# Attention tail of a four-layer graph kernel: one-hot picks in 16 bits, sums over heads on TensorE

## The edit

1. The one-hots are bfloat16. Both index lists come as bfloat16 through one transfer, and one compare makes both. `z` of the first tile and the left terms are cut into three bfloat16 parts that add up to the float32 value (`thirds_of`), and every pick is three bfloat16 products into one PSUM region.
2. The left terms are found in three portions of tiles (0 to 7, 8 to 16, 17 to 24), each in two halves of the edges. Four of the six `find` calls are put between steps of the GCN products (`FINDS`), the last two stay in the tail.
3. `right` moves ahead of `turn_h(23)`. The far rows are picked into two PSUM banks in turn (`pick_z`) and ScalarE copies them to SBUF (`far_out`); seven of the thirteen pairs are picked before the weights, the others between the sums (`LATER`).
4. The sum over heads is four float32 products with the identity per group (`sum_heads`); VectorE adds their PSUM result to the residual (`add_far`).

```diff
+    PARTS = ((0, 8), (8, 17), (17, TILES))
+    SUMS = (4, 0)
+    FINDS = [(6, 10), (6, 34), (10, 30), (11, 6)]
+    LATER = [(7,), (8, 9), (10, 11), (12,), (), (), ()]
...
+        def pick_thirds(out, hot, parts):
+
+            for n, part in enumerate(parts):
+                last = pe.matmul(out, hot, part, start=(n == 0), stop=(n == 2))
+            return last
+
+        def find(n, bank, free):
+
+            part, half = divmod(n, 2)
+            a, b = PARTS[part]
+            pe.wait_ge(T["halves"], part + 1)
+            pe.wait_ge(T["hot"], 1)
+            pe.wait_ge(*free)
+            w = HEADS * (b - a)
+            for t in range(13 * half, min(13 * half + 13, TILES)):
+                at = w * (t - 13 * half)
+                last = pick_thirds(k.ps[0:P, bank, at:at + w].rearrange("p (h t) -> p h t", t=b - a), equal(t), [x[:, :, a:b] for x in left_third])
+            last.then_inc(T["found"], 1)
...
+                last = pick_thirds(k.ps[0:P, 1, HEADS * t:HEADS * (t + 1)], chosen(t), [x[:, FEAT:FEAT + HEADS] for x in z_third])
...
+        def pick_z(f):
+
+            pe.wait_ge(*((T["copied"], f - 1) if f >= 2 else (C["copied"], NP - 1) if f else (C["read"], TILES - 1)))
             for t in range(2 * f, min(2 * f + 2, TILES)):
...
+                last = pick_thirds(k.ps[0:P, 3 if f % 2 else 5, FEAT * (t % 2):FEAT * (t % 2 + 1)], chosen(t), [x[:, 0:FEAT] for x in z_third])
             last.then_inc(T["far"], 1)
+
+        def sum_heads(n):
+
+            t0, t1 = QUADS[n]
+            pe.wait_ge(T["weighed"], n + 1)
+            if t1 - t0 > 2:
+                pe.wait_ge(T["scaled"], n + 1)
+            pe.wait_ge(*((T["done"], n - 1) if n >= 2 else (C["turned_out"], TILES) if n else (C["read"], TILES)))
+            for h in range(HEADS):
+                last = pe.matmul(k.ps[0:P, SUMS[n % 2], 0:DH * (t1 - t0)].rearrange("p (t c) -> p t c", c=DH), k.ident[:, 0:P],
+                                 scaled[n % 2][:, 0:t1 - t0, DH * h:DH * (h + 1)], start=(h == 0), stop=(h == HEADS - 1))
+            last.then_inc(T["summed"], 1)
...
+                if (p, u) in FINDS:
+                    n = FINDS.index((p, u))
+                    find(n, 7, (T["picked"], n) if n else (G["read"], TILES))
         dense_c(TILES - 1)
+        right()
         turn_h(TILES - 2)
+        pick_z(0)
         dense_z(TILES - 2)
-        right()
-        pe.wait_ge(C["z"], FIRST)
-        find(0, 1)
-        find(1, 3)
-        pe.wait_ge(C["read"], TILES - 1)
-        find(2, 5)
+        pick_z(1)
         turn_h(TILES - 1)
         dense_z(TILES - 1)
-        pe.wait_ge(C["z"], TILES - 1)
-        find(3, 7)
-        pe.wait_ge(C["turned_out"], TILES)
-        find(4, 0)
-        pe.wait_ge(C["z"], TILES)
-        pe.wait_ge(T["picked"], 2)
-        find_last(3)
-        for f in range((TILES + 1) // 2):
-            gather_z(f)
+        pick_z(2)
+        find(4, 7, (T["picked"], 4))
+        find(5, 2, (C["copied"], NP - 2))
+        for f in range(3, 7):
+            pick_z(f)
+        for n in range(len(QUADS)):
+            sum_heads(n)
+            for f in LATER[n]:
+                pick_z(f)
...
+        def far_out(f):
+
+            t1 = min(2 * f + 2, TILES)
+            act.wait_ge(T["far"], f + 1)
+            s.copy(far_z[:, 2 * f:t1, :], k.ps[0:P, 3 if f % 2 else 5, 0:FEAT * (t1 - 2 * f)].rearrange("p (t c) -> p t c", c=FEAT)
+                   ).then_inc(T["copied"], 1)
+
+        far_out(0)
+        far_out(1)
         rest(TILES - 1)
+        for f in range(2, 7):
+            far_out(f)
...
+                act.wait_ge(T["copied"], 2 * n + 2)
                 if n >= 2:
-                    act.wait_ge(T["done"], n - 1)
+                    act.wait_ge(T["summed"], n - 1)
                 for t in range(t0 + 2, t1):
                     for h in range(HEADS):
-                        last = s.activation(scaled[n % 2][:, t - t0, DH * h:DH * (h + 1)],
-                                            k.ps[0:P, FAR[(2 * n + 1) % len(FAR)], FEAT * (t % 2) + DH * h:FEAT * (t % 2) + DH * (h + 1)], ACT.Copy,
+                        last = s.activation(scaled[n % 2][:, t - t0, DH * h:DH * (h + 1)], far_z[:, t, DH * h:DH * (h + 1)], ACT.Copy,
                                             scale=al[:, t, h:h + 1])
                 last.then_inc(T["scaled"], 1)
+            for f in LATER[n]:
+                far_out(f)
...
+        def thirds_of(parts, rest, x, ready):
+
+            own.link(v.tensor_copy(parts[0], x))
+            own.link(v.tensor_tensor(rest, x, parts[0], ALU.subtract))
+            own.link(v.tensor_copy(parts[1], rest))
+            v.tensor_tensor(parts[2], rest, parts[1], ALU.subtract).then_inc(ready, 1)
...
+        def halves(a, b):
+
+            dve.wait_ge(C["z"], b)
+            thirds_of([x[:, :, a:b] for x in left_third], rest_left[:, :, a:b], left[:, :, a:b], T["halves"])
...
+            if i in (9, 18):
+                halves(*PARTS[i // 10])
+            if i in (10, 11, 19, 20):
+                pick((10, 11, 19, 20).index(i), 7)
...
+        def weigh(n):
+            t0, two = QUADS[n][0], min(2, QUADS[n][1] - QUADS[n][0])
+            dve.wait_ge(T["copied"], 2 * n + 1)
+            if n >= 2:
+                dve.wait_ge(T["summed"], n - 1)
+            v.tensor_tensor(scaled[n % 2][:, 0:two, :].rearrange("p t (h c) -> p t h c", h=HEADS),
+                            far_z[:, t0:t0 + two, :].rearrange("p t (h c) -> p t h c", h=HEADS),
                             a[:, t0:t0 + two, :].unsqueeze(3).to_broadcast([P, two, HEADS, DH]), ALU.mult).then_inc(T["weighed"], 1)
-            dve.wait_ge(T["weighed"], n + 1)
-            if N > 2:
-                dve.wait_ge(T["scaled"], n + 1)
-            own.link(v.tensor_tensor(both[:, :, 0:2 * DH], both[:, :, 0:2 * DH], both[:, :, 2 * DH:4 * DH], ALU.add))
-            own.link(v.tensor_tensor(both[:, :, 0:DH], both[:, :, 0:DH], both[:, :, DH:2 * DH], ALU.add))
-            v.tensor_tensor(x.rearrange("p t (h c) -> p t h c", h=HEADS), x.rearrange("p t (h c) -> p t h c", h=HEADS),
-                            both[:, :, 0:DH].unsqueeze(2).to_broadcast([P, N, HEADS, DH]), ALU.add).then_inc(T["done"], 1)
+
+        def add_far(n):
+            t0, t1 = QUADS[n]
+            x = k.x3[:, t0:t1, :].rearrange("p t (h c) -> p t h c", h=HEADS)
+            dve.wait_ge(T["summed"], n + 1)
+            v.tensor_tensor(x, x, k.ps[0:P, SUMS[n % 2], 0:DH * (t1 - t0)].rearrange("p (t c) -> p t c", c=DH)
+                            .unsqueeze(2).to_broadcast([P, t1 - t0, HEADS, DH]), ALU.add).then_inc(T["done"], 1)
+
+        weigh(0)
+        weigh(1)
+        for n in range(len(QUADS)):
+            add_far(n)
+            if n + 2 < len(QUADS):
+                weigh(n + 2)
```

More of the change, by code:

```diff
@@ L524, in main @@
     QUADS = [(t, min(t + 4, TILES)) for t in range(0, TILES, 4)]
-    FIRST = TILES - 4
-    FAR = (4, 1, 5, 6, 7, 0, 3, 2)
+    PARTS = ((0, 8), (8, 17), (17, TILES))
+    SUMS = (4, 0)
+    FINDS = [(6, 10), (6, 34), (10, 30), (11, 6)]
+    LATER = [(7,), (8, 9), (10, 11), (12,), (), (), ()]
     indexed, out_done = k.sem("att_indexed"), k.sem("att_stored")
-    T = sems("att_", "keys numbers lists hot right found picked shifted raised weights far weighed scaled done")
+    T = sems("att_", "keys lists hot halves found picked shifted raised weights far copied weighed scaled summed done")
     al, idx = k.al, k.st_i
@@ L531, in main, with equal @@
     scaled = [spare[:, 4 * FEAT * n:4 * FEAT * (n + 1)].rearrange("p (t c) -> p t c", c=FEAT) for n in range(2)]
[L532 to L536, removed]
+    far_z = spare[:, 8 * FEAT:(8 + TILES) * FEAT].rearrange("p (t c) -> p t c", c=FEAT)
+    big_f = k.big[0:P, :].bitcast(F32)
+    picked = [big_f[:, 512 * n:512 * (n + 1)] for n in range(2)]
+    late = big_f[:, 1024:1024 + TILES * HEADS].rearrange("p (t h) -> p t h", h=HEADS)
+    most = big_f[:, 1152:1152 + TILES]
+    rest_z, rest_left = big_f[:, 1280:1280 + ZW], big_f[:, 1600:1600 + TILES * HEADS].rearrange("p (h t) -> p h t", t=TILES)
+    one_hot = k.CT_all[:, :, :].rearrange("p t c -> p (t c)").bitcast(BF16)
+    thirds = k.whh[0:P, :, :].rearrange("f c n -> f (c n)").bitcast(BF16)
+    z_third = [thirds[:, ZW * n:ZW * (n + 1)] for n in range(3)]
+    left_third = [thirds[:, 800 + 128 * n:800 + 128 * n + TILES * HEADS].rearrange("p (h t) -> p h t", t=TILES) for n in range(3)]
+    left = k.left[:, :, :].rearrange("p t h -> p (t h)").rearrange("p (h t) -> p h t", t=TILES)
     here = k.gates_all[0:P, 0:TILES * TILES].rearrange("p (e t) -> p e t", t=TILES)
-    lists.append(k.gates_all[:, 640:640 + P])
     names, low_names = (k.extra[1][0:TILES, 128 * n:128 * n + P] for n in range(2))
+    far_names = k.extra[0][0:TILES, 0:P]
+    listed = [k.extra[0][0:TILES, 128 + 64 * n:192 + 64 * n].bitcast(BF16)[:, 0:P] for n in range(2)]
+    def equal(t):
+        return one_hot[0:P, P * t:P * (t + 1)]
     def chosen(t):
```

(111 more changed lines are left out.)

## The computation

```python
h = jnp.maximum(_layernorm(x, axis=-1), 0.0)
xt = jnp.matmul(h, weight).reshape(-1, heads, out_ch)        # heads 4, out_ch 64
row, col = (edge_index[0], edge_index[1])
alpha_l = jnp.einsum('ehd,hd->eh', xt[row], attn_l)
alpha_r = jnp.einsum('ehd,hd->eh', xt[col], attn_r)
alpha = jax.nn.softmax(jax.nn.leaky_relu(alpha_l + alpha_r, 0.01), axis=1)
tmp = jnp.einsum('nh,nhd->nd', alpha[:n], xt[col[:n]])        # n = 3125: only the first 3125 edges count
x = x + jnp.broadcast_to(tmp[:, None, :], (n, heads, out_ch)).reshape(n, heads * out_ch)
```

## Where the time went without the edit

| what | value |
|---|---|
| time, median of 3 runs | 1314.7 us (1312.56 to 1317.72) |
| time of the profiled execution | 1314.68 us |
| its span | 1312.9 us |
| TensorE / VectorE / ScalarE / GpSimd busy | 94% / 52% / 34% / 12% of the span |
| chain that ended last: TensorE / VectorE / ScalarE | 86% / 6% / 3% |
| last step of the GCN products on TensorE | about 1242.9 us |
| `right` | 1246.67 to 1256.7 us |
| `find`, `find_last` | 1256.65 to 1279.8 us |
| softmax weights ready | 1283.87 us |
| last add of the residual ends | 1304.76 us |

### Its profile

How to read it: one execution, slowest core, us unless ns; L and a number is a source line. 1 busy time by engine, 2 the same in 40 slices (tenths; PEclk the granted TensorE clock), 3 DMA queues, 4 the chain that set the end, 5 groups by cost and what they waited for, 6 DMA issues and landing times.

```text
span 1312.9 us, 23447 instructions
## 1 busy us (share of the span) xinstructions
PE 1238.3 (94%) x9553; PEld 976.5 (74%) x9553; DVE 687.8 (52%) x1874; ACT 441.3 (34%) x937; POOL 161.2 (12%) x338
## 2 busy tenths in 40 slices
PE   1699999989999999999999999999999998999994
PEld 1466666768999986666888887777776777889893
DVE  7866556764555744333355541453444556555626
ACT  2755554447676621111111121222221221122203
POOL 6710000220000000000111110000000112111200
PEclk9999999999999999999999999999999999999957
DMA  4100000013111111000444320111110121000003
GB/s 166 70 25 1 1 1 1 1 45 128 51 64 52 51 57 44 0 0 1 135 155 169 127 99 17 37 37 37 37 37 26 40 82 65 22 21 21 17 1 100
DMA packets 38600, 67.10 MB, mean 51 GB/s; under 512 B 4586, under 2 KB 23191, under 8 KB 38356
## 3 DMA queue, kind: packets, MB, share of 16 engines
q1 hardware_dynamic: 33872, 53.59, 12.0%
q10 hardware_dynamic: 4132, 10.63, 2.3%
q0 software_dynamic: 480, 1.30, 0.4%
HBM read 38.95 MB, written 26.56 MB: 50 GB/s over the span
## 4 chain that ended last, share of the span: by engine, by line
PE 86%; DVE 6%; ACT 3%; POOL 1%; DMA 1%; issue 1%; DVEq 0%; ACTq 0%
PE ps L467 38%; PE ps L1862 11%; PE ps L756 10%; PE ps L1886 4%; PE ps L723 3%; PE ps L817 3%; PE ps L819 3%; PE ps L712 3%; PE ps L843 2%; PE ps L823 2%; PE ps L821 2%; PE ps L789 1%; PE ps L876 1%; POOL st L679 1%; PE ps L883 1%
## 5 line engine op out<-in xcount | busy, mean ns | idle before, releaser
L467 PE MATMUL ps<-big,pairB 125*128 125x250 fp8e4 (+1 forms) x2600 | 302.9, 267 | 0.6 <-DVE big L1181 0.6
L467 PEld LDWEIGHTS ps<-big,pairB 125*128 125x128 f16 x2600 | 238.7, 98 | 30.1 <-issue 2.8
L1862 PE MATMUL ps<-pairA,adj 125*125 125x512 f16 x625 | 207.0, 404 | 0.0
L679 POOL TENSOR_TENSOR st<-st,mhalf 125x1 f32<-125x1 f32 x100 | 61.4, 614 | 865.8 <-DVE st L1276 865.8
L467 PE MATMUL ps<-adj,pairB 125*128 125x250 fp8e4 (+1 forms) x1300 | 147.3, 269 | 1.8 <-DVE pairB L1334 1.8
L467 PE MATMUL ps<-adj,pairA 125*128 125x250 fp8e4 (+1 forms) x1300 | 139.2, 268 | 0.0
L467 PEld LDWEIGHTS ps<-adj,pairB 125*128 125x128 f16 x1300 | 124.1, 99 | 17.1 <-DVE pairB L1334 2.0
L756 PE MATMUL ps<-pairA,adj 125*125 125x512 f16 x625 | 135.2, 380 | 0.0
L467 PEld LDWEIGHTS ps<-adj,pairA 125*128 125x128 f16 x1300 | 120.8, 98 | 19.3 <-issue 7.7
L1799 ACT ACTIVATE adj<-ps 125x450 fp8e4<-125x450 f32 (+6 forms) x191 | 97.3, 518 | 102.2 <-PE ps L1888 101.8
L1888 PEld LDWEIGHTS ps<-wih 128*128 128x128 bf16 x615 | 84.6, 144 | 51.9 <-issue 0.8
(11 more groups left out here) (276 smaller groups left out, 1708.2 us busy)
## 6 DMA issues: line engine op xcount, KB each, us to landing
t_adjTp<-big SPq DMA_DIRECT2D x25, 400.0 KB, 2.4
big<-t_adjTp ACTq DMA_DIRECT2D x25, 400.0 KB, 4.1
t_xh<-work SPq DMA_DIRECT2D x13, 256.0 KB, 2.0
pairB<-in_x SPq DMA_DIRECT2D x5, 640.0 KB, 11.2
t_h0p<-pairB SPq DMA_DIRECT2D x5, 640.0 KB, 2.9
work<-t_xh SPq DMA_DIRECT2D x25, 128.0 KB, 2.3
xin<-t_xh SPq DMA_DIRECT2D x25, 128.0 KB, 2.3
xin<-t_x2p SPq DMA_DIRECT2D x25, 128.0 KB, 2.0
```

The costliest lines, as they stand in the source:

```text
L467: last = pe.matmul(out, src[:, j, FEAT * part + 128 * c:FEAT * part + 128 * (c + 1)], rhs(j, p), start=(j + part == 0 and not begun), stop ...
L679: g.tensor_tensor(st[:, 9:10], st[:, 8:9], k.mhalf[:, 0:1], ALU.pow).then_inc(S[rstd], 1)
L1862: last = pe.matmul(k.ps[0:P, 6 + t % 2, :], k.adj[:, j, PITCH * i:PITCH * i + P], k.pairA[:, j, :], start=(j == 0), stop=(j == TILES - 1))
```

## Expected

TensorE bounds the kernel up to the weights, a ring of ScalarE and TensorE waits behind them. Weights unchanged and 30 us instead of 20.9 after them: 1314.7 + 9.1, 1324 us, range 1313 to 1337.

## Measured

The edit cost 0.97% of the run time.

The kernel takes 1328.4 us after the change (median of four runs, 1326.5 to 1329.7) against 1314.9 us before (median of four runs, one more than in the table above): ratio 1.0097, 95% interval 1.0082 to 1.0111. It is slower by about 13 us. The two profiled executions have spans of 1312.9 and 1327.4 us, 14.5 us apart.

The account below looks back on a forecast made before the run.

Parts of the forecast that it names:

- slower as the likeliest side: Whole kernel: slower by over 0.5% given chance 0.66, within 0.5% 0.25, faster by over 0.5% 0.09.
- a ring of waits behind the softmax weights: After the weights: scaling, sum, far picks and copies wait in turn; about 5 us a turn, four turns 20.
- the faster picks only pay for what the GCN loop took: Up to the weights: loop gains 9.6 us, weights some 29 us after the last `dense_c` against 39, at about 1283.
- The estimate of half of 212 ns: Last two `find` calls in the tail: a 16-bit product at half clock takes half of `find_last`'s 212 ns.
- VectorE's lighter load does not shorten this part: Behind the weights: VectorE, the limit of the earlier 20.9 us, has less work, but the program orders make a ring.
- The size of the stretch: From the weights to the rest's end: 30 us or more instead of 20.9.
- The full-clock figure: Stretch behind the weights at full clock: 26 us with every wait free, 28 with the handovers.
- The clock: Behind the weights: TensorE idle some 45% of each turn, so clock changes level or stays low; 30 us or more.
- The way to the other side: Tail at full clock throughout: picks end 6 us earlier, ring takes 25 us, kernel 1312 us; faster given 0.09.
- a scaling from SBUF: ScalarE's scaling of each group in the ring: taken as 1.74 us.
- TensorE alone set the time up to the weights: Up to the weights: TensorE's products run without a gap, picks follow in its own order; weights at about 1283 us.

## Looking back

### Why the prediction was right, and the terms that it mis-sized

The prediction said 1324 us, range 1313 to 1337, and slower as the likeliest side. The kernel took 1328.4 us, against 1314.9 before.

**The main cause is a ring of waits behind the softmax weights.** The program orders of the two engines close it: ScalarE scales group n, TensorE sums its heads, TensorE picks the next far rows only after that, ScalarE copies them, and only then scales group n+1. The stretch from the weights to the last add of the residual grew from 20.9 to 36.1 us. With the picks placed ahead of the sum, and nothing else changed, it took 20.5 us and the kernel 1314.5 us, 0.9993 of the time before. With the sums given back to VectorE it took 21.2 us and the kernel 1315.6 us. The prediction named this ring.

**That the faster picks only pay for what the GCN loop took: held.** The prediction put 9.6 us more in the loop for 150 small products, some 29 us instead of 39 from the end of the last dense product (`dense_c`) to the weights, and the weights at 1283 us. After the change the loop was 9.0 us longer (the products are busy for 9.2), the way to the weights was 28.7 us instead of 39.4, and the weights came at 1282.1 us. With one part instead of three in the loop, 100 products fewer, the kernel took about 5 us less, so what is put into the loop is paid. The sum agrees more closely than the executions do among themselves: in profiles of four kernels with the same work up to the weights the last dense product started 5.5 to 9.0 us later than before the change, and the way to the weights took 28.7 to 31.8 us, longest where the right-hand terms were picked at a mean granted clock of 0.58 to 0.60 instead of 0.94 to 1.00. What makes these executions differ stays open. The estimate of half of 212 ns for a 16-bit product at half clock was good: the 75 for the last left-hand terms took about 8 us at a granted clock of 0.50, some 105 ns each.

**That VectorE's lighter load does not shorten this part: held.** Per group it has 1.9 us of work instead of 3.05, and it waited 24 us in all for the sums.

**The size of the stretch was the miss.** The prediction had 28 us at full clock, near 40 at half clock, and took 30 for a clock that changes level or stays low. Measured were 36.1. The full-clock figure was good: with extra products keeping TensorE busy in its waits the granted clock stayed at 1.00 and the stretch took 29.4 us, four turns of the ring 21.8 instead of 20 and the rest 7.6 instead of 6, where 2 us for handovers had been added. The clock was the mis-sized part. Without the extra products three of the first four sums took 3.5 to 3.75 us instead of 1.96, and the stretch was 6.7 us longer, where the forecast gave the clock 2. The range held because its upper end left room for this.

The Trainium skill, TensorE: Matmul & The Clock Gate, section HAM oscillation, describes a loop whose waits for data drop the clock so that each next burst starts slow, and advises an order of the loop in which TensorE stays busy. The trace agrees, though the waits here are for ScalarE: with the picks ahead of the sums TensorE was busy for 5.0 and 4.2 of 5 us from 1285 us on, was granted 1.00, and summed in 1.89 us.

**The way to the other side did not happen, and its sum was slightly off.** The prediction's case for a faster kernel was full clock through the whole tail, with 6 us less for the picks and 25 us for the ring. By its own terms that gives 1312.8 us and not 1312. Measured was a granted clock of 0.50 in the last picks of left-hand terms.

**A smaller miss: a scaling from SBUF.** The prediction used 1.74 us, measured on eight activations that read PSUM; the same eight reading the copied rows in SBUF take 2.02 us, 0.28 us more in each turn.

**Not foreseen: what stands ahead of the exponential.** The prediction had TensorE alone set the time up to the weights. In ScalarE's order the copies of far rows come first, and the table load after them. VectorE was ready at 1277.1 us, the last copies, which wait for TensorE's picks, ended at 1279.6, the load took 1.28 us, and the exponential began at 1280.9. Before the change the load had run at 1265.3 in an idle time. The Trainium skill, ScalarE: Activation LUTs, section What ACT_TABLE_LOAD costs, has 1283 ns for a load, and the trace agrees with 1.28 us. Without this delay the weights would be up to 3.8 us earlier; that was not tried.

### What to carry to other kernels

When work goes from a busy engine to an idle one, follow one item around all engines in their program order: a producer placed behind the consumer of the group before it makes a ring, and its cost is the sum of the parts instead of the longest. Ask then whether the item's next input can be issued one step earlier; here that one swap was worth 14 us. A step that is moved between products of an engine that sets the pace is not hidden there: here 150 small products made the loop 9 us longer, and the tail up to the weights 11 us shorter. Even with the ring open the kernel took 0.9993 of the time before, no gain beyond the noise.

### What the runs showed of the hardware

- The waits in this ring cost twice, since a lower clock came with them: filled with 142 useless products of 256 columns, the same ring had a granted clock of 1.00 and took 6.7 us less (29.4 instead of 36.1).
- TensorE can be busy without a gap and yet be granted half clock. In the last two `find` calls after the change (32 columns each) it was busy for all of 8.0 us at 0.50, and the clock rose to 1.00 during the products of 256 columns that followed.
- The same instructions can meet another clock in another execution: the 75 products of `right` took 4.46 us in one profile (mean granted clock 1.00) and 7.21 us in another (0.58).
- The end does not follow the last add by a fixed time. In the two profiles of before and after the span ends 9.5 us after the add of group 5, the last full store: 1303.38 to 1312.9 us before, 1317.90 to 1327.4 us after. That would account for the last 1.1 us of the table, as group 6 follows 1.4 us behind group 5 before and 0.3 us after. In the profiles of the four experiments the time from that add to the end was 8.9 to 9.9 us, so it is no constant either, and what sets it was not tested.
